# A recurrent block with a routed feed-forward gate on one core: input in five parts, loads in another order, the overflow layer cut, and new instruction orders

## The chip, the core and the metric

The kernel runs on one core of a Trainium2 chip. The metric is the device time of one execution in microseconds (us). The profile's span, from the first to the last instruction of the core, is a little shorter than the time measured around the same execution.

## What is computed

x has 2048 tokens of 128 features, two sequences of 1024. A layer normalisation of x (xn) feeds two branches; the output is x + s * silu(g).

```
xn = layernorm(x)
# branch s: RWKV
h  = layer_norm(xn, g, b);  sx = h shifted by one token
k, v, r = (h*mix + sx*(1-mix)) @ wk, wv, wr          # r through sigmoid
x1 = xn + (r * wkv(decay, first, k, v)) @ wo         # wkv: a recurrence over time, kept in log space
h3 = layer_norm(x1, ...);  kf = square(relu(mix_k(h3) @ ffn_wk));  rf = sigmoid(mix_r(h3) @ ffn_wr)
s  = x1 + rf * (kf @ ffn_wv)
# branch g: 8 experts with room for 160 tokens each
eid = argmax(xn @ router_w + router_b);  rank = place of the token among those of its expert
y   = relu(xn @ w1[eid] + b1) @ w2[eid] + b2         where rank < 160
yov = relu(xn @ ow1 + ob1) @ ow2 + ob2               where rank >= 160
```

## The kernel before

A token tile is 128 tokens; 16 tiles make four blocks of 4 tiles (512 tokens). Every engine has one hand-written list of calls, and each call waits on semaphores for what it needs. Engines run their lists strictly in order, so a call that waits holds up all that stands behind it.

**Input.** SyncE issues the loads of x (first two tiles, next two, then three whole blocks), the small parameters, and the weights in two pieces (`wk`, `wv`, `wr` first, then all others, `ow1` and `ow2` last). VectorE takes statistics of a block (`x_stats`), GpSimd raises the variance to the power -0.5 (L332, two calls of 4 values a partition for each block: one for xn, one for h), VectorE normalises xn, ScalarE normalises h (`h_normalise`), TensorE transposes both (`turn_xn`, `turn_h`), ScalarE copies them out of PSUM (`copy_xn`, `copy_h`).

**Router.** `route_logits(b)` makes the logits of a block on TensorE (L458), `route_choose` on VectorE (from L1197) picks the expert once the logits of all tiles are there, `count_tokens` on TensorE (L468, L472) counts, `route_slots` on VectorE (to L1241) writes the slot of each token. Then GpSimd scatters 16 tiles to DRAM (L349). `load_slots` on SyncE (L261) reads the buffer back, into the memory of `mixed`; it waits for the scatters and for all products that read the first half of `mixed`. `turn_slots` on TensorE (L524) begins the expert stage. After the last expert's rows are stored, GpSimd gathers 16 tiles (L359), and `gate_silu` on ScalarE makes the gate of each block.

**Overflow layer.** `overflow_hidden` is a plain fp32 product in block 0 (L491, two passes); in blocks 1 to 3 `split_product` takes three passes with fp32r operands (L478 to L480), for which ScalarE (`xn_a`) and VectorE (`xn_b`, L1422) first split xn into two parts. `overflow_relu`, `overflow_out` (L504, 4 products of two passes a block), `overflow_bias`, `overflow_turn` (L514) and `overflow_tokens` follow.

**Attention and channel mix.** `shift_diff` and `mix_k`, `mix_v`, `mix_r` (L1160) prepare the projections `project_k`, `project_v`, `project_r` (L438). Scans and weights follow on VectorE and ScalarE, then `attention_out` (L564), the statistics of x1, `turn_h3`, `ffn_hidden`, `ffn_gate` and `ffn_out` (L601). `last_gated` and `last_finish` on VectorE (L1482, L1491) end the last block in two halves.

## Time and profile before

| | before |
|---|---|
| median of 3 runs | 125.88 us (125.05 to 127.88) |
| profiled execution | 123.86 us |
| its span | 122.1 us |
| busy PE / DVE / ACT / POOL | 90% / 84% / 76% / 45% |
| mean granted TensorE clock | 0.986 |

PE is TensorE, PEld its weight loads, DVE is VectorE, ACT ScalarE, POOL GpSimd, SP SyncE. The profiled execution's time is 1.76 us above its span; a shift of the last instruction moves both by the same amount. A busy share is a mean over stages that have different limits, so the stages have to be read one by one.

### The profile page before, as it was taken

What the parts mean: (1) busy time and instruction counts of PE and PEld (TensorE: products, weight loads), DVE (VectorE), ACT (ScalarE), POOL (GpSimd) and SP (SyncE); (2) the same over time, 40 slices, a digit from 0 to 9 for tenths busy, and PEclk for the clock granted to TensorE, in tenths of its full rate; (3) what the DMA queues carried; (4) which work ended last, traced back from release to release, by engine and by line L of the source; (5) the groups of instructions that cost most, each with busy time, mean ns of one, the idle gap of its engine ahead of it and who ended that gap; (6) DMA issues with size and microseconds to landing.
All of it is one profiled execution on the core that took longest, in us unless ns stands there. A gap on an engine that the chain in (4) does not pass through costs nothing. (4 is left out here: it accounts for less than half of the span.)

```text
span 122.1 us, 2157 instructions
## 1 busy us (share of the span) xinstructions
PE 110.1 (90%) x624; PEld 86.8 (71%) x624; DVE 101.9 (84%) x247; ACT 93.0 (76%) x188; POOL 54.6 (45%) x61
## 2 busy tenths in 40 slices
PE   4965899999999999999799969999999999997970
PEld 4954669544644666655499969998789897996960
DVE  0789980999999999999999999999997577480892
ACT  4054897889889799957599974987998967779720
POOL 6299400006879878850600005140018978877200
PEclk9999679999999999999999999999999999999999
DMA  3999998000011000005217651011111114103022
GB/s 88 254 262 352 352 321 255 6 0 16 27 43 41 32 22 15 14 9 144 79 11 244 141 173 32 8 48 27 27 27 32 40 43 117 35 22 100 9 86 86
DMA packets 15099, 11.11 MB, mean 91 GB/s; under 512 B 1292, under 2 KB 13606, under 8 KB 14960
## 3 DMA queue, kind: packets, MB, share of 16 engines
q1 hardware_dynamic: 14064, 9.67, 26.6%
q0 software_dynamic: 1024, 1.30, 3.9%
q8 instruction: 5, 0.08, 0.3%
q14 instruction: 6, 0.05, 0.1%
HBM read 8.36 MB, written 3.41 MB: 96 GB/s over the span
## 5 line engine op out<-in xcount | busy, mean ns | idle before, releaser
L349 POOL DMA_INDIRECT slot_rows<-xn,slot x16 | 20.9, 1308 | 19.4 <-DVE slot L1241 14.9
L332 POOL TENSOR_TENSOR rstd<-var_eps,minus_half 128x4 f32<-128x4 f32 x12 | 14.8, 1253 | 24.3 <-DVE var_eps L1378 21.8
L359 POOL DMA_INDIRECT moe<-y_rows,slot x16 | 16.9, 1055 | 14.6 <-issue 14.6
L601 PEld LDWEIGHTS bank<-wts,hid 128*128 128x128 f32 x128 | 15.4, 192 | 1.7 <-ACT hid L924 1.2
L601 PE MATMUL bank<-wts,hid 128*128 128x128 f32 x128 | 15.8, 276 | 0.7 <-ACT hid L924 0.7
L504 PE MATMUL bank<-hid,wts 128*128 128x512 f32 x32 | 14.4, 592 | 0.0
L1160 DVE SCALAR_TENSOR_TENSOR mixed<-diff,par,hT 128x512 f32<-128x512 f32 x20 | 14.1, 743 | 0.1
L438 PE MATMUL bank<-mixed,wts 128*128 128x512 f32 x24 | 11.3, 599 | 0.3 <-DVE mixed L1160 0.3
L886 ACT ACTIVATE e_hid<-bank,par 128x160 f32<-128x160 f32 x32 | 10.6, 410 | 0.8 <-PE bank L534 0.8
L919 ACT ACTIVATE hid<-bank 128x512 f32<-128x512 f32 x16 | 9.5, 593 | 1.8 <-PE bank L480 1.7
L534 PE MATMUL bank<-kT,w_sb 128*128 128x160 f32 x64 | 10.7, 299 | 0.0
L834 ACT ACTIVATE hid<-bank,par 128x512 f32<-128x512 f32 x16 | 10.5, 688 | 0.2
L504 PEld LDWEIGHTS bank<-hid,wts 128*128 128x128 f32 x32 | 6.0, 189 | 6.0 <-issue 5.0
L544 PE MATMUL bank<-e_hid,w_sb 128*128 128x160 f32 x64 | 10.0, 299 | 0.0
L924 ACT ACTIVATE hid<-hid 128x512 f32<-128x512 f32 x16 | 9.6, 626 | 0.0
L534 PEld LDWEIGHTS bank<-kT,w_sb 128*128 128x128 f32 x64 | 9.2, 190 | 0.0
L544 PEld LDWEIGHTS bank<-e_hid,w_sb 128*128 128x128 f32 x64 | 9.1, 190 | 0.0
L777 ACT ACTIVATE h_tok<-x_sb,h_bias,rstd 128x128 f32<-128x128 f32 x16 | 6.6, 482 | 2.0 <-DVE h_bias L1510 1.3
L609 PE MATMUL bank<-zeros 128*128 128x128 f32 x30 | 5.9, 387 | 1.7 <-POOL zeros L313 1.7
L478 PE MATMUL bank<-act_a,wk_a 128*128 128x512 f32 x16 | 7.2, 450 | 0.0
L438 PEld LDWEIGHTS bank<-mixed,wts 128*128 128x128 f32 x24 | 4.3, 189 | 4.1 <-issue 3.7
L609 PEld LDWEIGHTS bank<-zeros 128*128 128x128 f32 x30 | 5.7, 299 | 1.7 <-POOL zeros L313 1.7
(132 smaller groups left out, 259.6 us busy)
## 6 DMA issues: line engine op xcount, KB each, us to landing
w_sb<-w_dram SPq DMA_DIRECT2D x16, 256.0 KB, 5.3
wts<-weights_dram SPq DMA_DIRECT2D x1, 1152.0 KB, 8.3
x_sb<-x_dram SPq DMA_DIRECT2D x3, 256.0 KB, 4.1
out_dram<-x_sb SPq DMA_DIRECT2D x3, 256.0 KB
slot_rows<-zeros SPq DMA_DIRECT2D x1, 640.0 KB, 9.7
mixed<-slot_rows SPq DMA_DIRECT2D x1, 640.0 KB, 4.7
y_rows<-y_sb SPq DMA_DIRECT2D x8, 80.0 KB, 1.7
x_sb<-x_dram SPq DMA_DIRECT2D x2, 128.0 KB, 2.4
```

The lines of the kernel that those rows point to most:

```text
L332: nc.gpsimd.tensor_tensor(rstd[:, n, tls(b)], var_eps[:, n, tls(b)], minus_half[:, :], ALU.pow).then_inc(done, 1)
L349: nc.gpsimd.indirect_dma_start(slot_rows, bass.IndirectOffsetOnAxis(ap=slot[:, t:t + 1], axis=0), xn[:, t, :], None, bounds_check=SLOTS - ...
L359: nc.gpsimd.indirect_dma_start(moe[:, t, :], None, y_rows, bass.IndirectOffsetOnAxis(ap=slot[:, t:t + 1], axis=0), bounds_check=SLOTS - 1, ...
L438: nc.tensor.matmul(out[:, :], weight(name), mixed[:, b % 2, mixed_n, :], start=True, stop=True).then_inc(done, 1)
L504: last = nc.tensor.matmul(over_out_bank[b][:, :], weight("ow2", c), hid[:, b % 2, c, :], start=(c == 0), stop=(c == HC - 1))
L534: nc.tensor.matmul(hidden_bank[e * HC + c][:, 0:CAPACITY], w1_sb[:, e % RING, c * P:(c + 1) * P], bufT[:, e * CAPACITY:(e + 1) * CAPACITY] ...
L544: last = nc.tensor.matmul(y_bank[e][:, 0:CAPACITY], w2_sb[:, e % RING, c, :], e_hid[:, e % 2, c, :], start=(c == 0), stop=(c == HC - 1))
L601: last = nc.tensor.matmul(ffn_out_bank[b][:, t * P:(t + 1) * P], hid[:, b % 2, c, t * P:(t + 1) * P], weight("ffn_wv", c), start=(c == 0 a ...
L609: nc.tensor.matmul(bank[7][:, 0:P], zeros[:], zeros[:], start=True, stop=True)
L834: nc.scalar.activation(hid[:, b % 2, c, :], over_hidden_bank[n][:, :], ACT.Relu, bias=param("ob1", c)).then_inc(s["over_hidden_ready"], 1)
L886: nc.scalar.activation(e_hid[:, e % 2, c, :], hidden_bank[n][:, 0:CAPACITY], ACT.Relu, bias=param("b1", n)).then_inc(s["hidden_ready"], 1)
L1160: nc.vector.scalar_tensor_tensor(out=mixed[:, b % 2, n, :], in0=diff[:, b % 2, :], scalar=param(name), in1=hT[:, q, before], op0=ALU.mult, ...
```

## The change

1. **Input in five parts** (`PARTS`): block 0 in two halves, blocks 1 to 3 whole. Statistics, transposes, copies and logits go by part. One GpSimd call for each part now makes both roots (4 values a partition for a half, 8 for a block).
2. **Loads by first use**: `ow1` stands third among the large loads, `ow2` has a load of its own, and each consumer waits for its own piece.
3. **Overflow layer**: the first token tile is left out (no expert can be full in the first 128 tokens), so block 0 has 384 columns; block 1 is a plain fp32 product (`SPLIT_FROM = 2`), with no `xn_a(1)` and `xn_b(1)`.
4. **TensorE warm-up**: 12 products instead of 15 at the start, and four more between the first transposes (`keep_warm`).
5. **Last block**: `last_out` makes the last channel-mix product in halves in two banks, so that `last_gated(0)` waits for the first half only.
6. **Orders** of all five engines and the banks are new. `route_slots` follows `route_choose` at once, the v projections of blocks 1 to 3 come late, and `attention_out(0)` and `overflow_turn(2)` stand behind `turn_slots`.

The core of the diff:

```diff
+    PARTS = [slice(0, 2), slice(2, 4), slice(4, 8), slice(8, 12), slice(12, 16)]
+    SPLIT_FROM = 2
...
+        def over_cols(b):
+            return slice(P if b == 0 else 0, NB)
...
+            load_x(tls(1), x_loaded[1])
+            load_weights("ow1", "ow1", s["ow1_loaded"])
+            load_x(tls(2), x_loaded[2])
+            load_weights("wk", "wr", s["projections_loaded"])
+            load_x(tls(3), x_loaded[3])
+            load_weights("ow2", "ow2", s["ow2_loaded"])
+            load_weights("wo", "ffn_wv", s["weights_loaded"])
...
+                nc.gpsimd.tensor_tensor(rstd[:, 0:2, ts], var_eps[:, 0:2, ts], minus_half[:, :, 0:ts.stop - ts.start],
+                                        ALU.pow).then_inc(s["x_rstd"], 1)
...
-                if b == 0:
-                    pe.wait_ge(s["xnT_ready"], 1)
-                    nc.tensor.matmul(over_hidden_bank[n][:, :], weight("ow1", c), xnT[:, blk(b)], start=True,
-                                     stop=True).then_inc(s["over_hidden_done"], 1)
+                if b < SPLIT_FROM:
+                    cols = over_cols(b)
+                    pe.wait_ge(s["xnT_ready"], b + 2)
+                    nc.tensor.matmul(over_hidden_bank[n][:, cols], weight("ow1", c), xnT[:, b * NB + cols.start:(b + 1) * NB],
+                                     start=True, stop=True).then_inc(s["over_hidden_done"], 1)
...
+            def last_out(c, i, *free):
+                b, n = BLOCKS - 1, CHUNK // 2
+                if free:
+                    pe.wait_ge(*free)
+                pe.wait_ge(s["ffn_square_ready"], b * HC + c + 1)
+                for t in range(n):
+                    last = nc.tensor.matmul(last_out_bank[i][:, t * P:(t + 1) * P],
+                                            hid[:, b % 2, c, (i * n + t) * P:(i * n + t + 1) * P], weight("ffn_wv", c),
+                                            start=(c == 0 and t == 0), stop=(c == HC - 1 and t == n - 1))
```

The order on VectorE around the router, before: `counts` of the tokens are made while VectorE works on blocks 1 and 2, and `slot` is written behind that work.

```order
33 L1213 TENSOR_TENSOR onehot<-expert_code,code_max 128x128
34 L1219 SCALAR_TENSOR_TENSOR run<-run_mask,onehot 128x128
35 L1223 TENSOR_SCALAR base<-code_max 128x16
36 L1143 TENSOR_TENSOR diff<-hT 128x512 x2
37 L1160 SCALAR_TENSOR_TENSOR mixed<-diff,par,hT 128x512 x2
38 L1229 TENSOR_TENSOR code<-bank3,onehot 128x128
39 L1232 TENSOR_REDUCE rank<-code 128x16
40 L1236 TENSOR_TENSOR slot_f<-base,rank 128x16
41 L1237 TENSOR_SCALAR over<-rank 128x16
42 L1241 TENSOR_TENSOR slot<-slot_f,over 128x16
```

The same place of VectorE in the changed kernel:

```order
L1266 TENSOR_TENSOR onehot<-expert_code,code_max 128x128
L1272 SCALAR_TENSOR_TENSOR run<-run_mask,onehot 128x128
L1276 TENSOR_SCALAR base<-code_max 128x16
L1282 TENSOR_TENSOR code<-bank,onehot 128x128
L1285 TENSOR_REDUCE rank<-code 128x16
L1289 TENSOR_TENSOR slot_f<-base,rank 128x16
L1290 TENSOR_SCALAR over<-rank 128x16
L1294 TENSOR_TENSOR slot<-slot_f,over 128x16
L1198 TENSOR_TENSOR diff<-hT 128x512
L1215 SCALAR_TENSOR_TENSOR mixed<-diff,par,hT 128x512
```

The two differences (L1143, now L1198) and the two mixes (L1160, now L1215) have moved from between `base` and `code` to behind `slot`.

TensorE around the start of the expert stage, before, with what each row waits for (L504 is `overflow_out`, L564 `attention_out`, L514 `overflow_turn`, L524 `turn_slots`):

```order
88 L504 MATMUL bank<-hid,wts 128x512 [waits over_hidden_ready] x4
89 L564 MATMUL bank<-wts,wkvT 128x128 [waits wkvT_ready,over_ready]
90 L564 MATMUL bank<-wts,wkvT 128x128 x3
91 L514 MATMUL bank<-ident,over_outT 128x128 [waits over_outT_ready]
92 L514 MATMUL bank<-ident,over_outT 128x128 x3
93 L504 MATMUL bank<-hid,wts 128x512 [waits over_hidden_ready] x4
94 L524 MATMUL bank<-ident,mixed 128x128 [waits buf_loaded,over_hidden_ready]
```

The same place in the changed kernel (L528 is `overflow_out`, L453 a projection, L548 `turn_slots`, L538 `overflow_turn`; `attention_out(0)`, L590, comes at row 105):

```order
86 L528 MATMUL bank<-hid,wts 128x512 [waits over_hidden_ready] x4
87 L453 MATMUL bank<-mixed,wts 128x512 [waits mixed_v,over_outT_ready,projections_loaded]
88 L453 MATMUL bank<-mixed,wts 128x512 [waits mixed_v,over_hidden_ready,projections_loaded]
89 L528 MATMUL bank<-hid,wts 128x512 [waits over_hidden_ready] x4
90 L453 MATMUL bank<-mixed,wts 128x512 [waits mixed_v,over_hidden_ready,projections_loaded]
91 L548 MATMUL bank<-ident,mixed 128x128 [waits buf_loaded,over_hidden_ready]
92 L548 MATMUL bank<-ident,mixed 128x128 x3
93 L538 MATMUL bank<-ident,over_outT 128x128 [waits over_outT_ready,over_ready]
```

The three v projections now stand around the last `overflow_out`, just ahead of `turn_slots`, and one attention product and one transpose group have moved behind it.

## Rows read from the trace of the kernel before

**Rows 1.** The page's slices of 3.05 us: busy tenths, granted clock.
```profile
PE   4965899999999999999799969999999999997970
...
DVE  0789980999999999999999999999997577480892
...
PEclk9999679999999999999999999999999999999999
```

**Rows 2.** Timeline at the start of the expert stage: start, us, engine, line [idle before].
```profile
55.00 0.38 SPq L261 DMA_DIRECT2D mixed<-slot_rows  x1
55.55 3.60 PE L504 MATMUL bank<-hid,wts 128*128 128x512 f32 x8
59.86 1.06 PE L524 MATMUL bank<-ident,mixed 128*128 128x128 f32 x8 [0.71 <-DMA mixed<-slot_rows]
```

**Rows 3.** Timeline of the router on VectorE, and the first and last of 16 scatters.
```profile
21.02 0.29 DVE L1197 TENSOR_TENSOR logits<-bank,par 128x128 f32<-128x128 f32 x1 [3.19 <-PE bank L458]
...
23.55 0.15 DVE L1223 TENSOR_SCALAR base<-code_max 128x16 f32<-128x16 f32 x1
...
26.13 0.29 DVE L1229 TENSOR_TENSOR code<-bank,onehot 128x128 f32<-128x128 f32 x1
...
27.22 0.18 DVE L1241 TENSOR_TENSOR slot<-slot_f,over 128x16 int32<-128x16 f32 x1
...
28.29 1.55 POOL L349 DMA_INDIRECT slot_rows<-xn,slot  x1 [14.86 <-DVE slot L1241]
...
52.37 1.43 POOL L349 DMA_INDIRECT slot_rows<-xn,slot  x1 [0.30 <-issue]
```

**Rows 4.** Timeline: the gathers' first and last, and the end.
```profile
91.18 1.37 POOL L359 DMA_INDIRECT moe<-y_rows,slot  x1 [10.13 <-issue]
...
112.70 1.00 POOL L359 DMA_INDIRECT moe<-y_rows,slot  x1 [0.30 <-issue]
...
114.43 3.73 PE L601 MATMUL bank<-wts,hid 128*128 128x128 f32 x32
...
115.58 0.62 ACT L940 ACTIVATE kT<-moe 128x512 f32<-128x512 f32 x1
...
118.20 0.76 DVE L1482 SCALAR_TENSOR_TENSOR inv<-bank,inv 128x256 f32<-128x256 f32 x2
118.87 0.75 DVE L1491 TENSOR_TENSOR x_sb<-inv,xn 128x256 f32<-128x256 f32 x2
```

**Rows 5.** TensorE's busy time and granted clock in three stretches of the input stage.
```profile
7.60:12.65 5.05, 2.29 (x17) 1.00 0.91 329
12.65:16.60 3.95, 3.94 (x12) 0.59 1.05 334
16.60:21.02 4.42, 4.42 (x38) 0.98 0.95 299
```

**Rows 6.** Timeline of VectorE in the input stage, then of TensorE up to the counts.
```profile
6.91 0.87 DVE L1125 BATCH_NORM_STATS2 stats<-x_sb 128x6 f32<-128x128 f32 x4 [0.44 <-DMA x_sb<-x_dram]
...
8.17 0.16 DVE L1173 TENSOR_SCALAR var_eps<-mv 128x4 f32<-128x4 f32 x1
8.24 1.11 DVE L1133 TENSOR_SCALAR xn<-x_sb,mv,rstd 128x128 f32<-128x128 f32 x4
...
12.65 0.70 PE L491 MATMUL bank<-xnT,wts 128*128 128x512 f32 x1 [0.74 <-DMA wts<-weights_dram]
...
20.03 0.96 PE L458 MATMUL bank<-par,xnT 128*128 128x8 f32 x8
...
24.80 0.38 PE L468 MATMUL bank<-onehot,tri_less 128*128 128x128 f32 x2
25.02 0.39 PE L472 MATMUL bank<-run,ones 128*128 128x128 f32 x2
```

**Rows 7.** DMA issues by line: count, KB each, us from issue to landing.
```profile
wts<-weights_dram SPq DMA_DIRECT2D x1, 1152.0 KB, 8.3
x_sb<-x_dram SPq DMA_DIRECT2D x3, 256.0 KB, 4.1
...
wts<-weights_dram SPq DMA_DIRECT2D x1, 192.0 KB, 4.6
```

**Rows 8.** The page's group of plain fp32 passes; timeline of TensorE at three places.
```profile
L504 PE MATMUL bank<-hid,wts 128*128 128x512 f32 x32 | 14.4, 592 | 0.0
...
41.26 0.40 PE L478 MATMUL bank<-act_a,ow_a 128*128 128x512 f32 x1
41.50 0.39 PE L479 MATMUL bank<-act_b,ow_a 128*128 128x512 f32 x1
...
42.81 0.63 PE L514 MATMUL bank<-ident,over_outT 128*128 128x128 f32 x4
...
71.43 1.13 PE L564 MATMUL bank<-wts,wkvT 128*128 128x128 f32 x8 [1.16 <-DVE wkvT L1366]
```

More of the change, by code:

```diff
@@ L460, in route_logits, with keep_warm @@
                 last.then_inc(s["logits_done"], 1)
+            def keep_warm(n):
+                for _ in range(n):
+                    nc.tensor.matmul(logits_bank[:, NB - P:NB], zeros[:], zeros[:], start=True, stop=True)
             def count_tokens(*free):
@@ L512, in overflow_turn @@
                 pe.wait_ge(s["over_outT_ready"], b + 1)
-                for t in range(CHUNK):
+                for t in range(over_cols(b).start // P, CHUNK):
                     last = nc.tensor.transpose(over_turn_bank[b][:, t * P:(t + 1) * P],
@@ L607, in _ @@
             pe.wait_ge(s["zeros_ready"], 1)
-            for _ in range(WARM_UP):
-                nc.tensor.matmul(bank[7][:, 0:P], zeros[:], zeros[:], start=True, stop=True)
+            keep_warm(WARM_UP)
+            keep_warm(1)
+            turn_xn(0)
             turn_h(0)
-            turn_xn(0)
+            keep_warm(1)
+            turn_h(1)
             route_logits(0)
+            turn_xn(1)
+            keep_warm(2)
             overflow_hidden(0, 0)
-            turn_xn(1)
+            overflow_hidden(0, 1)
@@ L637, in _ @@
-            project_k(2, s["r_ready"], 1)
-            overflow_hidden(1, 1, s["over_hidden_ready"], 3)
-            overflow_hidden(1, 2, s["r_ready"], 2)
-            project_k(3, s["over_hidden_ready"], 4)
-            project_r(3, s["v_ready"], 3)
-            project_v(3, s["r_ready"], 3)
-            overflow_hidden(1, 3, s["over_hidden_ready"], 5)
-            overflow_out(0, s["k_ready"], 2)
-            overflow_hidden(2, 0, s["k_ready"], 3)
-            overflow_hidden(2, 1, s["over_hidden_ready"], 6)
@@ new lines, in _ @@
+            project_r(0, s["over_hidden_ready"], 1)
+            project_v(0, s["over_hidden_ready"], 2)
+            overflow_hidden(0, 3, s["xnT_ready"], 3)
+            count_tokens(s["over_hidden_ready"], 3)
+            overflow_hidden(1, 0, s["xnT_ready"], 4)
+            project_k(0, s["xnT_ready"], 5)
+            turn_h(3, s["logits_biased"], 1)
+            overflow_out(0, s["hT_ready"], 3)
+            turn_h(4, s["over_hidden_ready"], 4)
+            project_k(1, s["r_ready"], 1)
+            project_r(1, s["rank_hot"], 1)
@@ new lines, in _ @@
+            overflow_hidden(1, 1, s["over_hidden_ready"], 5)
+            project_r(2, s["k_ready"], 1)
+            overflow_hidden(1, 2, s["hT_ready"], 4)
+            overflow_hidden(1, 3, s["v_ready"], 1)
+            project_r(3, s["over_outT_ready"], 1)
+            overflow_hidden(2, 0, s["hT_ready"], 5)
+            overflow_hidden(2, 1, s["k_ready"], 2)
+            overflow_hidden(2, 2, s["r_ready"], 2)
+            project_k(2, s["over_hidden_ready"], 6)
+            project_k(3, s["r_ready"], 3)
@@ L655, in _ @@
+            overflow_hidden(2, 3, s["over_hidden_ready"], 7)
+            overflow_hidden(3, 0, s["over_hidden_ready"], 8)
+            overflow_out(1, s["r_ready"], 4)
+            overflow_turn(0, s["over_hidden_ready"], 9)
+            overflow_hidden(3, 1, s["over_hidden_ready"], 10)
+            overflow_hidden(3, 2, s["k_ready"], 3)
+            overflow_turn(1, s["k_ready"], 4)
             overflow_hidden(3, 3, s["over_hidden_ready"], 11)
             overflow_out(2, s["over_hidden_ready"], 12)
-            attention_out(0, s["over_ready"], 1)
```

753 lines of the change are left out of this document (380 added, 373 removed).

## The prediction

> **What bounds the kernel now.** I read the page's slices first [rows 1]. TensorE shows a 9 in nearly every slice from the fifth on, VectorE from about 12 to 90 us, and the granted clock has one dip, in the fifth slice. Two engines this full mean that one wait removed is worth little alone; what counts is when the chain of work begins and what stands in TensorE's list.
>
> Then I read the timeline around the one hand-over that splits the kernel, the start of the expert stage [rows 2]. TensorE finished the overflow layer at 59.15 us and waited 0.71 for the scattered tokens to come back: the reload was issued at 55.00 and `turn_slots` began at 59.86. So two chains arrive there within a microsecond: TensorE's own queue, and the router's chain. That chain is `route_choose` at 21.02 after 3.19 us of waiting for logits, the slots written at 27.40 (27.22 + 0.18), and 16 scatters from 28.29, of which the last begins at 52.37 [rows 3]. Of the 6.38 us from 21.02 to 27.40 VectorE spends 23.70 to 26.13 on work for blocks 1 and 2.
>
> The end has two chains as well [rows 4]. TensorE's last products end at 118.16 (114.43 + 3.73). The gathers run from 91.18 to 113.70, the last gate follows at 115.58, and VectorE's work on it ends just as TensorE does: `last_gated` starts at 118.20. A gain must come to both.
>
> **The router's start.** VectorE would have been ready at 17.83 (21.02 - 3.19) and the logits were not. In the change VectorE has the same work ahead of the router plus three small calls for the fifth part (two `var_eps`, one `h_bias`), 0.07 us apart from start to start [rows 6]: some +0.3 with their waits. The x of block 2 now has `ow1` ahead of it. Before it landed at 6.91 [rows 6] as the 804th KB of the load list; now it is the 1060th, which was block 3's place, 0.9 us later by an issue half a microsecond later and a landing slightly longer than the 4.1 us median [rows 7]. Half of `xn_normalise(0)` (1.11 us for four tiles [rows 6]) now fills the wait, and later loads find VectorE busy: net +0.3. VectorE is ready at 18.4. Joining the roots is costed at nothing: from below because the number of values is the same, from above because even twice a call's time would end ahead of VectorE's `xn_normalise` of that part; if that cover went, the last part's logits would be late by the excess.
>
> Are the logits there at 18.4? TensorE begins `overflow_hidden(0,0)` not at 12.65, when the whole weight load landed [rows 6], but once the second half's xn is transposed, about 11.3. From there it has three hidden products of 384 columns (2 passes of 0.32 each, three quarters of the 0.43 below, 1.9 us), 12 transposes (0.63 less the 0.2 of overlap for four, [rows 8]: 1.6), 14 logit tiles (0.96 for four, [rows 6]: 3.4): 6.9 us, so 18.2 at full clock. The clock is the open price. Between 12.65 and 16.60 the granted clock averaged 0.59, so 1.6 us of work was lost there, after a stretch in which TensorE was busy 2.29 of 5.05 us, with transposes and one group of logits only [rows 5]. The changed stage again begins with transposes and a few short products, but the long ones come 1.3 us sooner and four products on zeros stand in the gap. From below the loss is nothing, from above the same 1.6. I take 1.0. The router starts at 19.4, 1.6 us earlier.
>
> By the Trainium skill (TensorE: Matmul & The Clock Gate, Part 4: PE-mode transpose) transposes don't count as work for the clock in the way that products do. The rows fit that, since the dip followed the stretch of transposes; by the rule alone the four products on zeros would be all that speaks in the gap, and the loss would be nearer to the whole dip.
>
> **From the router to the expert stage.** With `route_slots` right behind, the time from the choice to the slots is 2.6 (21.02 to the scan's end, about where `base` is written, 23.55 [rows 3]), a hand-over of 0.1, the two count products 0.6 (24.80 to 25.41 [rows 6]), 0.1, and 1.27 for the slots (26.13 to 27.40): 4.6 instead of 6.4, so 1.8 earlier. Slots are written at 24.0 and the tokens are back at 56.5, **3.4 us earlier**; the scatters and the reload keep their lengths.
>
> Is TensorE there by 56.5? The counts end at 22.7 instead of 25.4: -2.7. In its list between the counts and `turn_slots`: two transpose groups more (+1.0, the last two parts of h), block 1 plain. A plain product is 2 passes of 0.43 (8 passes in 3.60 [rows 2], of which 0.59 is the last one's own [rows 8]), a split one 3 of 0.23 [rows 8], so +0.16 each and +0.7 in all; the first tile drops a quarter of `overflow_out(0)` (3.4 us) and one transpose, -1.0; `attention_out(0)` and `overflow_turn(2)` leave, -1.5. Sum -0.8, so TensorE arrives at 59.15 - 2.7 - 0.8 = 55.7 and waits 0.8. The v products stand here too: the reload waits for `project_v(2)`, which ends near 55.7 - 4.3 = 51.4, and the scatters end at 51.5 (54.9 - 3.4). A tie, costed at nothing; if TensorE were later, the reload would be later by the same.
>
> What leaves ScalarE and VectorE (one `xn_a`, one `xn_b`, shorter evictions) frees some 0.7 us on each. On VectorE it pays for small stalls that I expect at `running_max(0)` and `scan_q(0)`, behind a ScalarE list that has twelve normalisations at once; I cost both together at nothing.
>
> **From the expert stage to the end.** TensorE has the same list plus the 1.5 us that moved behind: -3.4 + 1.5 = -1.9. Its one large wait in this stage, 1.16 us for `wkvT` at 71.43 [rows 8], should shrink, since `attention_out(1)` now stands seven hidden products and two expert outputs later; between 0 and 1.16 I take 0.6. TensorE ends 2.5 us earlier. The gathers: behind `expert_turn(7)` stand two hidden products fewer and two transpose groups more, -0.3, so its rows come 2.2 earlier, and the last gate stands ahead of one more eviction (0.3): 2.5 as well. At the end one half of `last_gated` is done while TensorE still works, one call of the four after 118.20 [rows 4], 0.35.
>
> Sum: 2.5 + 0.35 = **2.85 us less**. The profiled execution would be 121.0 instead of 123.86. The median of the three runs stands 2.0 above that execution, so I forecast **123.0 us** against 125.88, a ratio of 0.977. Two per cent, 2.5 us here, is about what a measurement of this kernel can tell from no change; the forecast lies only just beyond it.
>
> **Rivals.**
> *The clock stays up.* No loss in the router's stretch: 1.0 more, 122.0. For it: four products on zeros and an earlier start. Against it: the gap [rows 5] is still mostly transposes.
> *The dip covers the router's stretch whole and reaches h as well.* 1.6 lost on the logits, and `copy_h(2)` is then late for VectorE too, another 0.7 at most: 2.85 - 1.3 = 1.5 less, 124.3. The Trainium skill (TensorE: Matmul & The Clock Gate, What's actually happening) has the low clock as the default that activity releases, which speaks for this rival as far as the gap counts as idle.
> *New waits eat the gain.* VectorE has hardly a gap between 25 and 90 us [rows 1] and its list is new; every mix that comes late holds TensorE, whose list now lacks spare work between `project_r(1)` and `project_k(3)`. With 0.3 to 0.8 us of room at these places, lateness of 2 us goes through: 125.2.
> *Slower.* Between `overflow_hidden(0,3)` and `count_tokens` TensorE has nothing to do, near 19.5 to 22, where before it had projections. If the clock falls there it runs at half through the dense stretch that follows, 0.5 us lost per us. From 5.7 us at half on, the whole gain is gone; with 8 us the time is 127.0. Against it: the one dip before lasted under 4 us [rows 5].
>
> **How the numbers follow.** Forecast with its own range of 122.0 to 124.0: 0.46, of which two thirds lie beyond 2%. Clock stays up or waits shrink further: 0.18, all faster. Dip whole: 0.13, within 2%. New waits: 0.15, within 2%. Slower mechanism: 0.08, some of it within 2%. Faster by over 2%: 0.31 + 0.18 = 0.49. Slower by over 2%: 0.07. Within: 0.44. The range leaves out the far end of the last case and the best of the second: 120.6 to 125.9.
>
> **What would show it.** The wait before the logits' first call shrinks from 3.19 to about 1, and that call stands at 19.4 (18.4 if the clock stays up). The slots are written near 24.0, the reload goes out near 51.6 and `turn_slots` starts near 56.5, after a short wait of TensorE for the DMA. If that wait is gone and the reload is held by `v_done`, the third rival has begun. The first gather starts near 88.7, TensorE ends near 115.7. A second dip of the granted clock behind 20 us would make the prediction wrong upwards; a start of `turn_slots` before 55.5 would make it wrong downwards.

## The result, and the profile after

| | before | changed kernel | ratio [95% interval] |
|---|---|---|---|
| median | 125.47 us (124.41 to 127.88) | **118.55 us** (117.54 to 120.80) | **0.945 [0.930, 0.960]** |
| same two, measured again | 125.36 us (122.74 to 127.30) | 118.33 us (117.78 to 119.23) | 0.960 [0.946, 0.973] |

The change made the kernel faster by 6.9 us, where 2.9 were forecast. The time lies outside the range. Both kernels lose TensorE clock in some of their executions, and the ratios leave out those that lost most of it, so in the second row 0.960 stands beside medians that give 0.944. The profile taken with the result (span 119.0, granted clock 0.971) is of an execution that lost clock, so the one read below is that of the changed kernel's second measurement, span 116.2, time 118.00, granted clock 0.993. Against it stands the profile of before, span 122.1: 5.9 less, and the forecast's sum was 2.85 less.

The timeline of the changed kernel at the hand-overs that answer to [rows 2], [rows 3] and [rows 4] (start, us, engine, line, operation, idle before and what ended it):

```profile
18.18 0.28 DVE L1250 TENSOR_TENSOR logits<-bank,par 128x128 f32<-128x128 f32 x1
...
21.42 0.29 DVE L1282 TENSOR_TENSOR code<-bank,onehot 128x128 f32<-128x128 f32 x1 [0.58 <-PE bank L492]
...
22.52 0.18 DVE L1294 TENSOR_TENSOR slot<-slot_f,over 128x16 int32<-128x16 f32 x1
...
48.14 1.00 POOL L364 DMA_INDIRECT slot_rows<-xn,slot  x1 [0.30 <-issue]
...
50.35 0.38 SPq L278 DMA_DIRECT2D mixed<-slot_rows  x1
...
54.73 0.63 PE L548 MATMUL bank<-ident,mixed 128*128 128x128 f32 x4 [0.94 <-DMA mixed<-slot_rows]
...
108.81 3.82 PE L640 MATMUL bank<-wts,hid 128*128 128x128 f32 x32
...
112.27 0.83 DVE L1536 SCALAR_TENSOR_TENSOR inv<-bank,inv 128x256 f32<-128x256 f32 x2
113.01 0.75 DVE L1545 TENSOR_TENSOR x_sb<-inv,xn 128x256 f32<-128x256 f32 x2
```

The wait of 3.19 us ahead of the logits' first call is gone, the slots are written at 22.70 instead of 27.40, `turn_slots` starts at 54.73 instead of 59.86, TensorE ends at 112.63 instead of 118.16, and VectorE 1.13 later instead of 1.46. Cut at these places, the 5.86 us close exactly:

| stretch | forecast | profile |
|---|---|---|
| start of the router | -1.6 | -2.84 (21.02 to 18.18) |
| choice to slots | -1.8 | -1.86 (6.38 to 4.52) |
| slots to `turn_slots` | 0 | -0.43 (32.46 to 32.03) |
| `turn_slots` to TensorE's end | +0.9 | -0.40 (58.30 to 57.90) |
| VectorE's tail | -0.35 | -0.33 (1.46 to 1.13) |

The windows of the changed kernel, first those that answer to [rows 5] (TensorE's busy time stands first, the granted clock third from the end), then from `turn_slots` to TensorE's end:

```profile
7.60:12.65 5.05, 4.40 (x26) 3.24 (x27) 4.98 (x31) 3.87 (x10) 4.63 (x3) 1.00 1.04 323
12.65:16.60 3.95, 3.95 (x33) 3.46 (x33) 3.95 (x13) 3.89 (x9) 0.38 (x1) 1.00 1.11 358
...
54.73:112.63 57.90, 57.16 (x418) 53.18 (x418) 51.01 (x117) 48.66 (x109) 23.24 (x20) 1.00 0.22 65
```

The same last stretch of the kernel before:

```profile
59.86:118.16 58.30, 55.73 (x406) 51.71 (x406) 48.68 (x106) 48.05 (x109) 22.34 (x20) 1.00 0.23 64
```

Two things are to be seen. The clock was not lost at 12.65 to 16.60 (1.00, before 0.59). And behind `turn_slots` TensorE idles 0.74 us (57.90 - 57.16) where it idled 2.57: the 1.43 us of work that came in fell into 1.83 us of waits that went.

The same kernel can still lose clock. In the execution profiled with the result it fell a little later, and the counts came so late that VectorE waited 3.38 us for them; its windows, and below them that row of its timeline:

```profile
16.60:21.02 4.42, 4.42 (x15) 3.05 (x15) 3.89 (x11) 4.05 (x11) 0.00 (x0) 0.53 1.00 301
21.02:25.00 3.98, 3.98 (x11) 2.20 (x10) 0.78 (x4) 1.32 (x3) 0.00 (x0) 0.66 0.02 5
```

```profile
24.15 0.29 DVE L1282 TENSOR_TENSOR code<-bank,onehot 128x128 f32<-128x128 f32 x1 [3.38 <-PE bank L492]
```

That is 3.4 us lost (4.42 x 0.47 + 3.98 x 0.34), and even so the span was 3.1 us shorter than before's. The rival "slower" expected a dip near there, but behind an idle stretch of TensorE ahead of the counts, at 19.5 to 22. This one began before that place and with no idle stretch: four transposes at 17.75 take 1.09 us, where they take 0.63 in the other profile.

In the experiments spans are those of the profiles, and "full clock" means executions with a mean granted clock of 0.993 or more: the kernel before takes 122.5 to 123.1 there (4 of the 40 that ran beside the experiments), the changed one 117.5 to 118.0 (4 of its 8). By the medians of these, 122.66 and 117.79, the change is worth 4.9 us at equal clock; the other 2 us of the result go with clock, which the kernel before loses more often.

### The profile page after: what moved, and what is told of

Its sections match the earlier page's. It is cut to its first block, busy times and chain, and to the rows that moved or that the text cites. A ratio compares the mean times of both kernels' runs of the same rounds, so it can differ in the third digit from the quotient of the medians.

```text
span 119.0 us, 2159 instructions
## 1 busy us (share of the span) xinstructions
PE 111.0 (93%) x621; PEld 87.0 (73%) x621; DVE 101.0 (85%) x249; ACT 92.4 (78%) x189; POOL 53.4 (45%) x58
## 4 chain that ended last, share of the span: by engine, by line
PE 39%; POOL 17%; issue 17%; DMA 12%; DVE 6%; ACT 4%; SPq 1%; POOLq 0%; DVEq 0%; ACTq 0%
POOL slot_rows L364 13%; PE bank L558 7%; PE bank L568 7%; POOL moe L374 4%; DMA mixed<-slot_rows 3%; PE bank L473 3%; DMA x_sb<-x_dram 3%; PE bank L512 3%; PE bank L453 3%; DMA moe<-y_rows,slot 3%; PE bank L627 2%; PE bank L590 2%; DMA slot_rows<-xn,slot 2%; PE bank L431 2%; DMA y_rows<-y_sb 1%
## 5 line engine op out<-in xcount | busy, mean ns | idle before, releaser
L374 POOL DMA_INDIRECT moe<-y_rows,slot x16 | 18.0, 1128 | 5.0 <-issue 5.0
L356 POOL TENSOR_TENSOR rstd<-var_eps,minus_half 128x4 f32<-128x4 f32 x4 | 5.2, 1309 | 31.0 <-DVE var_eps L1431 31.0
L1215 DVE SCALAR_TENSOR_TENSOR mixed<-diff,par,hT 128x512 f32<-128x512 f32 x20 | 14.5, 745 | 0.3
L886 ACT ACTIVATE hid<-bank,par 128x512 f32<-128x512 f32 (+1 forms) x16 | 10.1, 660 | 4.5 <-PE bank L512 4.4
L528 PE MATMUL bank<-hid,wts 128*128 128x512 f32 (+1 forms) x32 | 13.5, 566 | 0.0
L453 PE MATMUL bank<-mixed,wts 128*128 128x512 f32 x24 | 13.4, 675 | 0.0
L627 PEld LDWEIGHTS bank<-wts,hid 128*128 128x128 f32 x96 | 11.6, 192 | 1.2 <-ACT hid L978 0.5
L627 PE MATMUL bank<-wts,hid 128*128 128x128 f32 x96 | 12.2, 277 | 0.2
L528 PEld LDWEIGHTS bank<-hid,wts 128*128 128x128 f32 x32 | 6.0, 190 | 5.8 <-issue 4.5
L453 PEld LDWEIGHTS bank<-mixed,wts 128*128 128x128 f32 x24 | 4.7, 214 | 5.4 <-issue 5.2
L351 POOL TENSOR_TENSOR rstd<-var_eps,minus_half 128x8 f32<-128x8 f32 (+1 forms) x5 | 7.2, 1444 | 3.0 <-DVE var_eps L1226 3.0
L512 PE MATMUL bank<-xnT,wts 128*128 128x384 f32 (+1 forms) x16 | 7.8, 589 | 0.1
L1497 DVE SCALAR_TENSOR_TENSOR inv<-rT,bank 128x512 f32<-128x512 f32 x3 | 2.1, 685 | 6.3 <-PE bank L627 6.3
```

Of the source, the lines that this page charges most:

```text
L374: nc.gpsimd.indirect_dma_start(moe[:, t, :], None, y_rows, bass.IndirectOffsetOnAxis(ap=slot[:, t:t + 1], axis=0), bounds_check=SLOTS - 1, ...
L453: nc.tensor.matmul(out[:, :], weight(name), mixed[:, b % 2, mixed_n, :], start=True, stop=True).then_inc(done, 1)
L512: nc.tensor.matmul(over_hidden_bank[n][:, cols], weight("ow1", c), xnT[:, b * NB + cols.start:(b + 1) * NB], start=True, stop=True).then_i ...
L528: last = nc.tensor.matmul(over_out_bank[b][:, cols], weight("ow2", c), hid[:, b % 2, c, cols], start=(c == 0), stop=(c == HC - 1))
L627: last = nc.tensor.matmul(ffn_out_bank[b][:, t * P:(t + 1) * P], hid[:, b % 2, c, t * P:(t + 1) * P], weight("ffn_wv", c), start=(c == 0 a ...
L886: nc.scalar.activation(hid[:, b % 2, c, cols], over_hidden_bank[n][:, cols], ACT.Relu, bias=param("ob1", c)).then_inc(s["over_hidden_ready ...
```

## Experiments

### The changed kernel again

> The changed kernel once more, unaltered. Clock theory (the gain beyond the forecast is TensorE's clock: the changed kernel does not fall to half in the router's stretch, as the kernel before does between 12.65 and 16.60 us): in an undisturbed execution the granted clock stays near 1.0 from 10 to 30 us, VectorE's wait for the counts (3.38 us in the execution profiled first) is under 1 us, the span is 115.5 to 116.5. Order theory (the gain comes from the lists, whatever the clock does): the wait of 3.38 us for the counts stays in all executions, and the gain lies behind turn_slots.

118.33 us, span 116.2: the profile shown above. The gain is there and stands beyond the forecast's range.

### Is it the clock?

The kernel before with eleven products on zeros (`b1_keep`; the same lines stand 3, 2, 3 and 3 times around the first transposes and logits):

```diff
+            for _ in range(3):
+                nc.tensor.matmul(bank[7][:, 0:P], zeros[:], zeros[:], start=True, stop=True)
             turn_h(0)
```

> The kernel before with eleven more products on zeros, placed in TensorE's gaps between 7.6 and 12.65 us. Clock theory: the stretch 12.65 to 16.60 is granted 0.9 or more instead of 0.59, the logits are there some 1.6 us earlier, and the kernel is 1 to 1.6 us faster than before. Order theory: the clock may stay up, but the time is within 0.5 us of before, since the scatters and TensorE's queue meet at the expert stage anyway.

Its windows in the input stage:

```profile
7.60:12.65 5.05, 3.98 (x32) 3.66 (x32) 5.01 (x27) 1.81 (x4) 5.05 (x6) 1.00 0.98 324
12.65:16.60 3.95, 3.82 (x22) 2.64 (x22) 3.26 (x10) 3.84 (x9) 0.29 (x1) 1.00 1.03 339
```

The windows show the dip gone. The wait for the logits is 1.67 instead of 3.19, the choice stands at 19.63, and the span is 120.5, 1.6 less: the whole dip, and it reaches the end one for one. The median is 123.18 against 125.36, seven of ten executions at full clock (122.35 to 123.29), where the kernel before has 1 of 13. The ratio 0.999 [0.992, 1.007] says only that at equal clock the two are the same kernel.

The changed kernel without its four products on zeros (`a1_no_keep`):

```diff
-            keep_warm(1)
             turn_xn(0)
             turn_h(0)
-            keep_warm(1)
...
             turn_xn(1)
-            keep_warm(2)
```

> The changed kernel without the four products on zeros between the first transposes. Clock theory with these four as its cause: the clock is at half for 3 to 4 us somewhere between 12 and 24 us in every execution, and the time is 2 to 3.5 us above the changed kernel. Clock theory with the earlier ow1 as its cause: the clock stays up, within 0.5 us of the changed kernel. Order theory: within 0.5 us of it whatever the clock does.

117.94 us, 0.955 [0.944, 0.967], span 116.1, and 12.65 to 16.60 again at 1.00, though TensorE was busy 3.93 us of the 5.05 ahead (4.40 with them; 2.29 before). The four products are not what keeps the clock.

`ow1` as the last load, so that the hidden products come late (`a2_late_ow1`; its split in ScalarE's list moved with it, and the x of block 3 now goes ahead of `wk`):

```diff
-            load_weights("ow1", "ow1", s["ow1_loaded"])
             load_x(tls(2), x_loaded[2])
-            load_weights("wk", "wr", s["projections_loaded"])
             load_x(tls(3), x_loaded[3])
+            load_weights("wk", "wr", s["projections_loaded"])
             load_weights("ow2", "ow2", s["ow2_loaded"])
             load_weights("wo", "ffn_wv", s["weights_loaded"])
+            load_weights("ow1", "ow1", s["ow1_loaded"])
```

> The changed kernel with ow1 as the last load and its split on ScalarE behind the first copies: the load order undone for the overflow layer's first product. Its hidden products begin near 12.7 instead of 10.84 us. Clock theory with the earlier ow1 as cause: the dip is back in every execution, 2 to 3.5 us above the changed kernel. If ow1 only matters by its own lateness: TensorE's 1.5 us of products shift behind the transposes, the logits are 0.5 to 1.5 us late and the time is up by as much at most.

119.33 us, 0.966 [0.945, 0.986]; its two executions at full clock take 118.20 and 118.58, some 0.6 more than the changed kernel's. In the profile the logits come 0.55 late and the clock stays at 1.00 after 3.53 us of busy time in 5.05. So neither the early `ow1` nor the zeros carries the clock alone; with the input in halves TensorE has more in that stretch in all three. Which part of it suffices was not told apart, and each of these profiles is one execution: of four, three kept full clock without the zeros and two with `ow1` last.

### The overflow layer

The first tile computed again (`c1_first_tile`), and block 1 split again (`c2_split1`, with `xn_a(1)` behind `copy_h(2)`, `xn_a(3)` behind `overflow_relu(1, 3)` and `xn_b(1)` between choice and slots):

```diff
-            return slice(P if b == 0 else 0, NB)
+            return slice(0, NB)
```

> The changed kernel with the first token tile back in the overflow layer: 0.85 us more of TensorE before the counts, 1.0 more between them and the expert stage. Router theory: the 0.94 us wait before turn_slots takes the second part and VectorE's readiness hides the first, so 0 to 0.4 us slower at the same clock. Queue theory (TensorE's work is the bound everywhere): 1.8 us slower.

```diff
-    SPLIT_FROM = 2
+    SPLIT_FROM = 1
```

> The changed kernel with block 1 of the overflow layer split in three passes again (xn_a(1) on ScalarE, xn_b(1) on VectorE, 0.62 and 0.68 us; TensorE 0.7 us less; xn_a(3) moves behind overflow_relu(1, 3)). Router theory: VectorE's extra call stands between the choice and the slots where it waits 0.58 anyway, ScalarE's delays the copies of h by 0.5: 0 to 0.6 us slower at the same clock. Queue theory: 0.7 us faster, since TensorE has less to do.

`c1_first_tile`: 118.93 us, 0.957 [0.943, 0.972]; at full clock 118.20, 118.23 and 118.93. The tile is worth some 0.4, a quarter of the 1.85 that its products add up to (0.85 ahead of the counts, 1.0 behind them). `c2_split1`: 119.95 us, 0.969 [0.959, 0.978]. Its one execution at full clock takes 120.05, span 118.2, which is 2.0 more than in the changed kernel's profile, though TensorE has 0.7 us less to do; the other three, at a clock of 0.980 to 0.986, take 119.79 to 120.23, where the changed kernel takes 118.66 and 119.23 at 0.985. In the profile `turn_slots` waits 1.52 us for the slots and the first gather starts 0.75 later (85.47 against 84.72). The other 1.3 comes behind that, where TensorE waits 1.65 for `hid`; the section on the engines below returns to it. The same edit alone in the kernel before (`b3_plain`: block 1 plain, `xn_a(1)` and `xn_b(1)` out, on top of the eleven products):

```diff
-                if b == 0:
-                    pe.wait_ge(s["xnT_ready"], 1)
+                if b < 2:
+                    pe.wait_ge(s["xnT_ready"], b + 1)
...
-                    pe.wait_ge(s["xn_split_b"], b)
+                    pe.wait_ge(s["xn_split_b"], b - 1)
```

> The kernel before with the eleven products and block 1 plain, nothing moved. By the engines: VectorE 0.68 us less, ScalarE 0.6 less, TensorE 0.7 more. If TensorE's list bounds it (the forecast's sum), span 121.2 against 120.5; if VectorE's, 119.8; no change if both are tied. The run with both edits against this one gives the worth of the earlier slots.

122.55 us, 0.985 [0.975, 0.994], at full clock 122.08 to 122.76 against 122.35 to 123.29 with the products alone: 0.3 to 0.5 gained, span 120.9. The plain product is worth little by itself and more inside the new order, by these runs 0.6 to 2 us.

### The way from the choice to the slots

The changed kernel with the slots 1 us later (`c3_slots_late`) and 0.9 us earlier (`d1_choose_first`):

```diff
             route_choose()
-            route_slots()
             shift_diff(1)
             mix_k(1)
+            route_slots()
```

> The changed kernel with route_slots behind shift_diff(1) and mix_k(1) on VectorE: the slots are written 1.0 us later or a little less (1.3 of work, of which the 0.58 wait for the counts takes a part), nothing else is moved. Router theory (the chain slots, scatters, reload sets the start of the expert stage, TensorE has 0.94 us to spare there): turn_slots 0.7 to 1.0 later, and the same at the end, so 0.7 to 1.0 us slower than the changed kernel at the same mean granted clock. Queue theory (TensorE's list sets it): under 0.2 us.

```diff
-            ow1_low()
-            wk_low()
             route_choose()
+            ow1_low()
             route_slots()
+            wk_low()
```

> The changed kernel with ow1_low and wk_low behind route_choose on VectorE (ow1_low in the place of the wait for the counts, wk_low behind the slots). In an undisturbed execution the logits are done at about 17.5 while VectorE works on the two lows until 18.18. Router theory: the choice starts near 17.55, the slots, turn_slots and the end come 0.5 to 0.6 us earlier. Queue theory: TensorE reaches turn_slots no sooner, gain under 0.2 us.

`c3_slots_late`: 118.91 us, 0.958 [0.943, 0.973]; three of its four executions take 118.29 to 119.02 at a clock of 0.981 to 0.985, the changed kernel's at 0.985 118.66 and 119.23, so the later slots cost nothing that shows. The profile has the reason: the slots are written at 23.65 instead of 22.70, but the 16 scatters take 24.00 us instead of 25.55, and `turn_slots` starts at 54.58. `d1_choose_first`: 119.12 us, 0.962 [0.941, 0.983], at full clock 117.94 and 118.25, span 116.1. Its `turn_slots` starts 1.1 us sooner and without a wait, and the end does not move. TensorE in that profile:

```profile
53.59 0.63 PE L548 MATMUL bank<-ident,mixed 128*128 128x128 f32 x4
...
57.22 1.13 PE L590 MATMUL bank<-wts,wkvT 128*128 128x128 f32 x8 [0.19 <-DVE wkvT L1419]
```

Under four us behind the start, TensorE waits for `wkvT`: it has run up to VectorE, whose list is no shorter. The first gather comes at 84.48, only 0.24 us sooner.

The same move in the kernel before, on top of the eleven products (`b2_slots`; on TensorE the counts one hidden product earlier):

```diff
             route_choose()
+            route_slots()
             shift_diff(1)
             shift_diff(2)
             mix_v(1)
             mix_r(1)
-            route_slots()
```

> The kernel before with the eleven products on zeros (as in the earlier run) and the slots' calculation right behind the choice on VectorE (two differences and two mixes of blocks 1 and 2 now behind it), and the counts one hidden product earlier on TensorE. It tests the forecast's term of 1.8 us for the shorter way from the choice to the slots, alone. Both theories: slots written near 24.1 instead of 26.0. Theory P: turn_slots is 1.2 to 1.9 earlier than 57.9 as far as TensorE gets there, the end 0.7 to 1.8 earlier than in the run with the products alone (span 120.5, median 123.2). Theory V: VectorE's work is the same in sum, so the end is within 0.4 of that run, and TensorE waits about 1.3 more for the mix of block 1 behind the counts.

126.89 us, ratio **1.033 [1.021, 1.046]**, span 123.3 against 120.5 with the products alone. The slots are written at 23.88 and the reload goes out at 49.64, 4.0 us sooner; `turn_slots` comes at 60.69, 2.8 us later, and waits for nothing: TensorE's list arrives there late. Why is in its timeline right behind the counts, and in the window below it:

```profile
22.40 1.02 PE L491 MATMUL bank<-xnT,wts 128*128 128x512 f32 x2
25.88 6.23 PE L438 MATMUL bank<-mixed,wts 128*128 128x512 f32 x10 [2.46 <-DVE mixed L1168]
```

```profile
25.00:30.00 5.00, 4.12 (x6) 1.84 (x7) 2.70 (x5) 1.32 (x3) 4.08 (x4) 0.66 0.12 39
```

The mix of block 1 now stands behind the slots, so TensorE idles 2.46 us, and then the granted clock is 0.66: ten passes take 6.23 us (4.53 in the run with the products alone). VectorE in turn waits 2.30 for TensorE. By the Trainium skill (TensorE: Matmul & The Clock Gate, HAM oscillation — how this bites in real kernels) a wait between stretches of products can bring the low clock back; these rows agree, with a shorter wait than in the kernel that the Trainium skill describes there.

With block 1 plain and its first hidden product put into that gap (`b4_plain_slots`, `b2_slots` and `b3_plain` together):

```diff
             overflow_hidden(0, 3, s["hT_ready"], 3)
+            overflow_hidden(1, 0, s["rank_hot"], 1)
             project_v(1, s["logits_biased"], 1)
```

> The kernel before with the eleven products, the slots right behind the choice, and now also block 1 of the overflow layer as a plain fp32 product, without its two splits, its first hidden product moved into the place where TensorE waited 2.46 us for the mix of block 1. That wait was followed by five us of granted clock at 0.66 and a loss of 2.8 us at the end. Theory: it is TensorE's idle time there, not the slots' place, that cost so much, and the plain product is what fills it: the wait shrinks by 0.9 to about 1.3, less clock is lost, and the end lies 1.5 to 3 us ahead of the run with the slots alone (span 123.3), near 121. Rival (the way from the choice to the slots is worth its 1.8 us once TensorE has work): below 119.5.

123.99 us, 1.004 [0.996, 1.013]; at full clock 123.11 to 124.21, 2.9 us ahead of `b2_slots` by the medians and still 1.3 behind `b3_plain` without the earlier slots (122.55). What was gained over `b2_slots` is clock: seven of ten executions are at full clock and none of the four of `b2_slots`, while at a clock of 0.98 this run takes 125.42 to 126.05 and that one 125.09. In the profile the wait is 1.61, and the clock behind it stays at 1.00 (25 to 30 us); this execution lost its clock ahead of the wait (0.72 over 20 to 25 us). So the rival falls: in the old list the shorter way costs 1.3 us even at full clock. That filling the wait is what keeps the clock fits the count of executions, and is not shown by this profile.

### Which engine sets the end?

Work added to the changed kernel: four calls on VectorE between `scan_q(1)` and `numerator(0)` (`p1_dve_more`), eight products on zeros on TensorE ahead of the second `turn_slots` (`p2_pe_more`). They were sized wrong beforehand: in the profiles the four calls take 0.79 us (43.90 to 44.69), not 1.3, and the eight products 1.79 us (58.44 to 60.23), not 0.9.

```diff
             scan_q(1)
+            dve.wait_ge(s["slot_ready"], 1)
+            for scratch in (logits, is_max, code, run):
+                nc.vector.tensor_tensor(scratch[:, :, :], expert_code[:], expert_code[:], ALU.add)
```

> The changed kernel with four idle additions on VectorE (128x128, into tiles that nothing reads any more) between the second scan of q and numerator(0), near 44.5 us of its undisturbed profile. Four such calls one behind another take some 0.33 us each from start to start, so 1.3 us. Theory V (from the choice of the expert to 90 us VectorE is the engine that never waits, and its list carries the time): the end is 1.0 to 1.3 us later, near 117.3 us in the span against 116.2, and TensorE waits longer for wkvT, h_tok or mixed. Theory P (what the forecast used: TensorE's list from turn_slots to the end sets the time, VectorE has room of 0.3 to 0.8 us): turn_slots stays at 54.7 and the end moves by at most 0.5.

```diff
                 pe.wait_ge(s["buf_loaded"], 16)
+                if g == 1:
+                    for _ in range(8):
+                        nc.tensor.matmul(turn_slots_bank[g][:, 0:P], zeros[:], zeros[:], start=True, stop=True)
```

> The changed kernel with eight products on zeros on TensorE (128x128 fp32, 0.11 us each, 0.9 together) ahead of the second group of turn_slots, near 55.5 us. Theory P: the end is 0.9 later, span near 117.1. Theory V: TensorE lags its inputs less and its waits behind that place are shorter; the end moves by 0.3 or less. Both engines tied closely would give 0.9 here and 1.3 in the run with more VectorE work.

At full clock `p1_dve_more` takes 119.25 and 119.74, 1.2 to 2.2 more than the changed kernel, and `p2_pe_more` 119.08 and 119.20, 1.1 to 1.7 more (medians 120.48 and 119.94; ratios 0.982 [0.963, 1.000] and 0.973 [0.954, 0.992]). Extra work on either engine makes the end later. On TensorE 1.1 to 1.7 of 1.79 us arrive. On VectorE more arrives than was put in, so the list alone is not the answer, and the profile has two parts. From the slots to the first gather it takes 62.79 us instead of 62.02 (84.86 - 22.07 against 84.72 - 22.70), 0.77 more: the list passes the four calls on in full. The slots were written 0.63 earlier in this execution, so the first gather is only 0.14 later. Yet the end is 1.3 later, and the rest arose behind that gather. TensorE's one new wait was

```profile
102.54 1.13 PE L627 MATMUL bank<-wts,hid 128*128 128x128 f32 x8 [1.53 <-ACT hid L978]
```

and ScalarE had just stood 3.64 us (2.58 in the changed kernel) at `gate_silu(1)` for a gather. The seventh and eighth gather in this profile:

```profile
94.76 2.52 POOL L374 DMA_INDIRECT moe<-y_rows,slot  x1 [0.30 <-issue]
97.58 1.02 POOL L374 DMA_INDIRECT moe<-y_rows,slot  x1 [0.30 <-issue]
```

The same two in that of the changed kernel:

```profile
94.60 1.00 POOL L374 DMA_INDIRECT moe<-y_rows,slot  x1 [0.31 <-issue]
95.91 1.66 POOL L374 DMA_INDIRECT moe<-y_rows,slot  x1 [0.30 <-issue]
```

From the first gather to the last instruction it is 30.16 us with the long gather and 29.04 without. This splits all 13 profiles of the new order. In four (`c1_first_tile`, `c2_split1`, `p1_dve_more`, `f2_dve_gate_late`) the seventh gather takes 2.52 to 2.88 us and the rest 30.16 to 30.44; in the other nine the gather takes 1.00 and the rest 29.04 to 29.28, or 29.57 in `c5_last_whole`, which ends its last block later by intent.

Two runs move the gate that waits for it, with and without the extra VectorE work:

```diff
-            gate_silu(1)
             ffn_relu(2, 0)
             fk_a(3)
             ffn_square(2, 0)
             ffn_tanh(3)
             ffn_relu(2, 1)
+            gate_silu(1)
```

> The run with 1.3 us more on VectorE, and in ScalarE's list gate_silu(1) now behind ffn_relu(2, 1) instead of ahead of ffn_relu(2, 0). That run ended 1.3 later, but its VectorE stood at the third normalisation of x1 at 86.06 (85.88 without) and at the fourth at 93.49 (93.70 without), and TensorE's one new wait was 1.53 us at 102.54 for hid from ScalarE, which had stood 3.64 us at gate_silu(1) waiting for a gather. Theory G (the gather behind gate_silu(1) sets the end there, and VectorE had about 1 us of room): with the gate later the wait of 1.5 goes and the span is 116.2 to 116.5 (time near 118.1). Theory V (VectorE's work itself reaches the end): the span stays at 117.2 to 117.6.

> The changed kernel with that move of gate_silu(1) alone. ScalarE's wait of 2.58 us for the gather shrinks to near 0 to 1.5, but in the undisturbed profile TensorE waited only 0.3 us in all behind 98 us, so theory G gives a gain of at most 0.3 where nothing is late (span 115.9 to 116.2) and 1 us less spread. Against it: if the gates come later for VectorE's gate_block(1), it ends up to 0.5 later.

`f2_dve_gate_late`: 120.93 us, 0.962 [0.948, 0.975], at full clock 119.43 and 119.64, as much as with the gate in its old place. That does not clear the gather. The one profile, of an execution at a clock of 0.975, has the long gather again (2.54), ScalarE waits 1.89 us for one at a later gate, and TensorE waits 1.73 in all for `hid`: the wait has moved and not gone. `f1_gate_late`: 119.12 us, 0.947 [0.935, 0.960], at full clock 117.73 and 117.80, spans 115.9 and 116.0: no gain that can be told from the changed kernel's, and no less spread either (117.73 to 120.36); its profile has the short gather.

So VectorE's list and TensorE's both reach the end, and a third term of 1.1 us, one gather on GpSimd that ScalarE waits for, is there in some executions. What makes that gather long was not tested.

### The last block

```diff
-                dve.wait_ge(s["ffn_out_done"], BLOCKS + i)
+                dve.wait_ge(s["ffn_out_done"], BLOCKS + 1)
```

> The changed kernel, in which both halves of last_gated wait for the whole last product, as before the change. The forecast has 0.35 us for the halves: last_gated(0) then starts behind TensorE's end (112.63 in the undisturbed profile, where it starts at 112.27 now), and the span grows by 0.35 to 0.4, from 116.2 to 116.6. Rival: the gate of the last tiles ends as late as TensorE, so the first half can't start earlier anyhow, and nothing moves.

```profile
109.73 3.90 PE L640 MATMUL bank<-wts,hid 128*128 128x128 f32 x32
...
113.68 0.75 DVE L1536 SCALAR_TENSOR_TENSOR inv<-bank,inv 128x256 f32<-128x256 f32 x2 [0.37 <-PE bank L640]
114.35 0.75 DVE L1545 TENSOR_TENSOR x_sb<-inv,xn 128x256 f32<-128x256 f32 x2
```

VectorE ends 1.47 us behind TensorE (115.10 - 113.63), with the halves 1.13: 0.34, as forecast. The time, 119.31 us, 0.971 [0.959, 0.982], can't carry so small a term, as each of its executions has a clock of 0.985 or less. From the first gather to the end it is 29.57 here and 29.04 to 29.28 in the profiles with the halves.

## Why the prediction was wrong

The direction was right; the size was less than half. Two terms failed: the clock lost ahead of the logits, put at 1.0 us and 0 in the profile, and TensorE's waits behind `turn_slots`, of which 0.6 us were to go and 1.8 went. Step by step:

- **VectorE ready at 18.4, logits at 18.2 at full clock**: VectorE at 18.18, near enough. The last logit tile was done at 17.54, 0.7 sooner: the hidden products begin at 10.92 and not 11.3, and the sum has 12 transposes at 1.6 us, where its own figures (0.43 for four) make 1.3. It did not count, as VectorE was the later.
- **"I take 1.0" for the clock lost ahead of the logits**: the first step that failed. Both bounds, 0 and 1.6, were given, and the profile shows 0. `b1_keep` measured the dip's price in the kernel before as 1.6 us at the end, in the spans of one profile each. The rival "clock stays up" had the mechanism, but the reason I gave for it, the four zeros, is not the cause (`a1_no_keep`). The loss near the whole dip that the prediction drew from the rule on transposes did not come; as hidden products stood in that stretch too, the rule itself was not tested.
- **Choice to slots 1.8 shorter**: 1.86. Right in size, and the step was still misread. As a term of its own that reaches the end it is refuted: alone in the old order it cost 2.8 us, 1.7 of them clock (`b2_slots`), with block 1 plain and at full clock still 1.3 (`b4_plain_slots` against `b3_plain`), and 0.9 us more of it in the new order started the stage 1.1 us sooner and moved the end by nothing (`d1_choose_first`).
- **"The scatters and the reload keep their lengths"**: the scatters did (25.51 against 25.55), the reload to `turn_slots` took 4.38 instead of 4.86. With that 0.4 and the 1.2 at the router's start, the stage began at 54.73 where 56.5 was forecast. The scatters' length is not fixed, though: 24.00 in `c3_slots_late`, 23.66 in `b2_slots`, 26.35 in `p1_dve_more`.
- **TensorE waits 0.8 for the slots**: 0.94, and 0.84 in the execution that lost clock. The number is right, and that is luck in part: TensorE was there at 53.79 and not at 55.7, and the tokens came as much sooner.
- **"+1.5 moved behind, 0.6 of the wkvT wait back"**: this is the second step that failed, a term mis-sized. 1.8 us of waits went, not 0.6. I looked at one wait, 1.16 us. TensorE's waits behind 59.8 us in the kernel before (what it waited for, us in total, times, longest) show another 0.2 for `wkvT` and one of 0.7 for `hid`; the row for `slot_rows` is the wait ahead of `turn_slots`, not part of this stretch:

```profile
PE bank L564 <- DVE wkvT L1366: 1.4, 2, 1.2
PE bank L601 <- ACT hid L924: 0.7, 1, 0.7
PE bank L524 <- DMA mixed<-slot_rows: 0.7, 1, 0.7
```

  In the changed kernel the same view, from 50 us on, has 0.9 for the slots and nothing else over 0.4; the waits for `wkvT` and `hid` are gone:

```profile
PE bank L548 <- DMA mixed<-slot_rows: 0.9, 1, 0.9
PE bank L617 <- DVE mixed L1215: 0.4, 2, 0.2
PE bank L600 <- DVE h_tok L1188: 0.3, 1, 0.3
```

- **The gathers 2.5 sooner at their end, like TensorE**: the first starts at 84.72, 6.5 sooner and not 2.5, the 16 take 23.62 us instead of 22.52, and they end 5.4 sooner (108.34 against 113.70). The path kept step with TensorE, but not with the length that was assumed.
- **Tail 0.35**: 0.33, and 0.34 by `c5_last_whole`. Right.
- **Rival "new waits eat the gain"**: did not happen. VectorE waited 0.58 and 0.42 us between the choice and 90 us, and no mix came more than 0.2 us late. **Rival "slower"**: a dip came in some executions near the place that it named, but ahead of it and with TensorE busy, so by another cause; in the profile of the result it cost 3.4 us, and the change was still faster.

Together: 1.2 at the router's start (1.0 of it the clock), 0.4 at the reload, 1.3 behind `turn_slots`, which make the 3.0 us between 2.85 and 5.86. The medians lie another us apart, since the kernel before loses clock in nearly every execution and the changed one in fewer; the forecast took the kernel before's loss from one profile alone.

The method failed at one point. I added up hand-overs along one chain, the router's. Work added to TensorE or to VectorE makes the end later (`p1_dve_more`, `p2_pe_more`), so on both sides of 55 us the work and the idle time of both lists count. By that account TensorE's end moved 5.53: 2.64 us less busy time (110.15 to 107.51, of which 1.6 is the dip) and 2.9 us less idle time. My reading is that the new order is worth more than its edits because a wait that one edit opens is filled by another: plain products of block 1 stand ready where the slots hold VectorE. The runs fit that and do not show it: the gain of `b4_plain_slots` over `b2_slots` is clock, and a part of what `c2_split1` costs beyond `b3_plain` is the long gather. How the reordering shares the gain stays open.

## What to carry to other kernels

- When two engines are both full, price a new order by each engine's busy and idle time from end to end, not by how much earlier one hand-over happens. A hand-over that comes 4 us sooner was worth nothing while the list of the engine that takes it arrived later.
- Before moving work ahead on one engine, name what the other one does in that time. An idle stretch of 2.5 us on TensorE was followed by 1.7 us more lost in clock (ten passes took 6.23 us instead of 4.53).
- A dip of the granted clock in the profile is a term of its own: fill the gap ahead of it with products on zeros in the old kernel, and its price (here 1.6 us) is measured before anything is rebuilt.
- When you add work to an engine to see whether it sets the end, read from the trace how long the addition took and at which row the end became late. Here both additions were sized wrong, and over 1 us of the delay put down to VectorE arose at a gather.

## What the runs showed of the hardware

- The granted clock varies from one execution of the same program to the next: the kernel before had means from 0.954 to 0.997 over 40 executions, 122.5 to 127.5 us. The Trainium skill (TensorE: Matmul & The Clock Gate, What's actually happening) has the number of slow products at a kernel's start differ from run to run; the two profiles of the changed kernel differ too, but at 17 to 25 us (0.53 and 0.66 in one, 1.00 in the other).
- In the changed kernel the clock fell in one execution at 16.60 to 21.02 although TensorE had been busy 3.95 us of the 3.95 before, with transposes, 128x8 logits and one hidden product. Busy time alone did not hold it.
- Waits of TensorE of 0.94 us (changed kernel) and 1.74 us (`p1_dve_more`) at `turn_slots` left the clock at 1.00 behind them. In `f2_dve_gate_late` a wait of 2.41 us there was followed by 0.69 from 57 to 61 us.
- The length of GpSimd's indirect DMAs changed with what VectorE did beside them. With VectorE's four added calls (0.79 us) in their stretch, the 16 scatters take 26.35 us (`p1_dve_more`) and 26.37 (`f2_dve_gate_late`) instead of 25.55. The long gather of 2.52 to 2.88 us stands beside a row of two-operand VectorE calls and starts between 0.12 us ahead of the first of them (L1503 in the changed kernel) and 0.25 behind it. In the nine profiles with a gather of 1.00 it starts 0.20 or 0.21 ahead, and there the next gather, not this one, takes 1.65 or 1.66. Why is not shown.
